# Landmark attention: token-to-landmark scores by 32-row parts of the array, in pairs

**Profile.** The page is one execution under the profiler, slowest core; times in us unless marked ns, Lnnn a source line. Parts: engine busy times, 40 slices in busy tenths (PEclk is TensorE's granted clock), DMA queues, the critical chain, the costliest instruction groups (busy, mean ns, idle before and its releaser), DMA issues. The chain is left out here.

```text
span 1164.0 us, 18626 instructions
## 1 busy us (share of the span) xinstructions
PE 817.8 (70%) x6284; PEld 688.1 (59%) x6284; DVE 558.5 (48%) x1679; ACT 428.4 (37%) x1104; POOL 453.7 (39%) x456
## 2 busy tenths in 40 slices
PE   5799999999996877765656656246557656676560
PEld 4687555896774766654555556235446446566560
DVE  4756856776757466543322222175654323222224
ACT  2675456543543554411233333224212113333330
POOL 4200400356204554454054555431545513545554
PEclk9899899998997999877887888668657778777875
DMA  9999993004004000011222222220101102222215
GB/s 235 219 214 214 214 209 77 4 4 129 17 2 127 1 27 26 33 38 37 50 77 76 79 76 66 99 105 1 33 30 40 42 27 79 79 75 75 76 47 196
DMA packets 125756, 94.72 MB, mean 81 GB/s; under 512 B 10496, under 2 KB 116480, under 8 KB 125664
## 3 DMA queue, kind: packets, MB, share of 16 engines
q1 hardware_dynamic: 113472, 71.19, 25.9%
q0 software_dynamic: 10176, 21.65, 5.1%
q10 hardware_dynamic: 2016, 0.69, 0.3%
HBM read 34.12 MB, written 59.38 MB: 80 GB/s over the span
## 5 line engine op out<-in xcount | busy, mean ns | idle before, releaser
L726 POOL DMA_INDIRECT expert_rows<-y,goal x190 | 182.5, 960 | 229.2 <-ACT y L760 180.6
L479 POOL DMA_INDIRECT sorted_rows<-rows_x,row_of x128 | 126.6, 989 | 103.0 <-DVE row_of L544 66.5
L838 PE MATMUL banks<-routed_high,t_high 128*128 x192 | 72.3, 377 | 109.3 <-DVE t_low L778 103.3
L838 PEld LDWEIGHTS banks<-routed_high,t_high 128*128 128x128 f32 x192 | 48.3, 251 | 121.3 <-issue 121.3
L1012 ACT ACTIVATE ys<-banks,wtab 128x128 f32<-128x128 f32 x256 | 73.3, 372 | 73.2 <-PE banks L1125 43.5
L778 DVE TENSOR_TENSOR t_low<-banks,t_high 128x512 fp32r<-128x512 f32 x48 | 33.2, 692 | 124.3 <-ACT t_high L737 117.7
L795 DVE TENSOR_TENSOR h<-sg,banks 128x512 f32<-128x512 f32 x48 | 33.0, 688 | 124.2 <-ACT sg L744 70.2
L1125 PE MATMUL banks<-w,hT 128*128 128x128 f32 x512 | 74.3, 291 | 24.8 <-DVE hT L1056 24.6
L423 PE MATMUL banks<-x_high,w_high 128*128 128x512 f32 x192 | 90.4, 471 | 0.0
L1125 PEld LDWEIGHTS banks<-w,hT 128*128 128x128 f32 x512 | 70.8, 205 | 32.9 <-DVE hT L1056 28.9
L760 ACT ACTIVATE y<-banks,part 128x128 f32<-128x128 f32 x192 | 54.9, 369 | 73.7 <-remote 37.4
(11 more groups left out here) (307 smaller groups left out, 1961.8 us busy)
## 6 DMA issues: line engine op xcount, KB each, us to landing
sorted_rows<-zeros SPq DMA_DIRECT2D x32, 1120.0 KB, 17.2
tile<-sorted_rows SPq DMA_DIRECT2D x192, 70.0 KB
routed_low<-in_ffn_w SPq DMA_DIRECT2D x8, 512.0 KB, 3.8
w<-in_ffn_w SPq DMA_DIRECT2D x20, 192.0 KB, 5.7
expert_rows<-y,goal POOLq DMA_INDIRECT x190
routed_down<-in_ffn_w SPq DMA_DIRECT2D x8, 256.0 KB, 5.5
sorted_rows<-rows_x,row_of POOLq DMA_INDIRECT x128
r_home<-expert_rows SPq DMA_DIRECT2D x2, 1024.0 KB, 5.7
```

Source lines behind the costliest of these rows:

```text
L479: POOL.indirect_dma_start(sorted_rows, bass.IndirectOffsetOnAxis(self.row_of[:, g, 4 * part + t:4 * part + t + 1], 0), rows_x[:, 4 * g + t ...
L726: POOL.indirect_dma_start(expert_rows, bass.IndirectOffsetOnAxis(goal[:, 4 * q + i:4 * q + i + 1], 0), y[q % 6][:, i * P:(i + 1) * P], Non ...
L838: PE.matmul(ps, t_high[q % 2][:, rows], routed.high[:, w, :].rearrange("p o c -> p (o c)"), start=True, stop=False)
```

**Starting point.**

| | before |
|---|---|
| median of 3 runs | 1167.66 us (1160.41 to 1168.77) |
| profiled execution, its own time | 1165.27 us |
| its span | 1164.0 us |
| busy: TensorE matmul, weight load | 817.8 us (70%), 688.1 us (59%) |
| busy: VectorE, ScalarE, GpSimd | 558.5, 428.4, 453.7 us |
| mean granted TensorE clock | 0.827 |

**Task.**

```python
q = q / scale
k_lm = k.reshape(Bb, H, m, Nn // m, hd).mean(axis=-2)
q_lm = q.reshape(Bb, H, m, Nn // m, hd).mean(axis=-2)
kernel1 = jax.nn.softmax(jnp.einsum('bhnd,bhmd->bhnm', q, k_lm), axis=-1)
...
SV = kernel1 @ iterative_inv(kernel2) @ (kernel3 @ v)
SV = SV.transpose(0, 2, 1, 3).reshape(Bb, Nn, C)
out = SV @ w_proj
```

**Modification.** A tile's scores become four matmuls of 32 rows and 256 columns, each part having four heads and a bank of its own (banks 0 to 3, half of each used). A half of the scores is a pair of parts. VectorE reads a half from two banks. The E1 transposes move from banks 3 and 4 to 4 and 5, the values from bank 5 to 6, and the transpose of sv from bank 6 to bank 4, which it shares with the first half of the E1 transposes; two waits keep these apart.

```diff
--- before.py
+++ after.py
@@ -1237,6 +1237,10 @@
             def product(b):
                 return banks[:, 2 * b:2 * b + 2, :].rearrange("p g (k c) -> p (g k) c", c=P)
 
+            def half1(h):
+
+                return banks[:, 2 * h:2 * h + 2, 0:4 * M].rearrange("p g (k m) -> p g k m", m=M)
+
             def item(i):
 
                 k = PAIRS[i % NK]
@@ -1365,13 +1369,13 @@
                         if t > 1:
                             SCL.wait_ge(*sv_mm(t - 1))
                         SCL.copy(E1T[t % 2][:, 4 * h:4 * h + 4, :],
-                                 bank[3 + h][:, :].rearrange("p (k t) -> p k t", t=P)).then_inc(*t1_ready.inc)
+                                 bank[4 + h][:, :].rearrange("p (k t) -> p k t", t=P)).then_inc(*t1_ready.inc)
 
                 def evict_sv(t):
                     SCL.wait_ge(*svT_mm(t + 1))
                     if t > 1:
                         SCL.wait_ge(*pr_mm(t - 1))
-                    SCL.copy(svT[t % 2][:, :], bank[6][:, 0:P]).then_inc(*svT_ready.inc)
+                    SCL.copy(svT[t % 2][:, :], bank[4][:, 0:P]).then_inc(*svT_ready.inc)
 
                 for n in range(NT + 3):
                     if n < NT:
@@ -1500,16 +1504,16 @@
 
                 def softmax1(t):
                     for h in range(2):
-                        i = 2 * t + h
-                        DVE.wait_ge(*s1_mm(i + 1))
+                        scores, most = half1(h), m1[h][:, :].rearrange("p (g k) -> p g k", k=4)
+                        DVE.wait_ge(*s1_mm(2 * t + h + 1))
                         if t > 1:
                             DVE.wait_ge(*t1_mm(2 * t - 2))
-                        DV(DVE.tensor_reduce(out=m1[h][:, :], in_=pv(bank[i % 3]), axis=AX, op=ALU.max))
-                        DVE.tensor_tensor(E1[t % 2][:, h * 512:(h + 1) * 512].rearrange("p (k m) -> p k m", m=M),
-                                          pv(bank[i % 3]), m8(m1[h][:, :]), ALU.subtract).then_inc(*e1_in.inc)
+                        DV(DVE.tensor_reduce(out=most, in_=scores, axis=AX, op=ALU.max))
+                        DVE.tensor_tensor(E1[t % 2][:, h * 512:(h + 1) * 512].rearrange("p (g k m) -> p g k m", k=4, m=M),
+                                          scores, most.unsqueeze(3).broadcast_to([P, 2, 4, M]), ALU.subtract).then_inc(*e1_in.inc)
 
                 def divide1(t):
-                    o = bank[5][:, 0:NK * WC].rearrange("p (k c) -> p k c", c=WC)
+                    o = bank[6][:, 0:NK * WC].rearrange("p (k c) -> p k c", c=WC)
                     DVE.wait_ge(*sv_mm(t + 1))
                     if t > 1:
                         DVE.wait_ge(*svT_mm(t - 1))
@@ -1659,21 +1663,26 @@
                 PE.wait_ge(*KB_ready(B))
 
                 def scores1(t):
+
                     b = t // TB
                     for h in range(2):
-                        i = 2 * t + h
-                        if i > 2:
-                            PE.wait_ge(*e1_in(i - 2))
-                        PE.matmul(bank[i % 3][:, :], qT[:, t * P:(t + 1) * P], KB[:, b, h * 512:(h + 1) * 512],
-                                  start=True, stop=True).then_inc(*s1_mm.inc)
+                        if t:
+                            PE.wait_ge(*e1_in(2 * t + h - 1))
+                        for g in (2 * h, 2 * h + 1):
+                            rows = slice(32 * g, 32 * g + 32)
+                            last = PE.matmul(bank[g][:, 0:4 * M], qT[rows, t * P:(t + 1) * P], KB[rows, b, 4 * M * g:4 * M * (g + 1)],
+                                             start=True, stop=True)
+                        last.then_inc(*s1_mm.inc)
 
                 def transpose1(t):
                     PE.wait_ge(*e1_ready(2 * t + 2))
+                    if t > 2:
+                        PE.wait_ge(*svT_ready(t - 2))
                     for h in range(2):
                         if t:
                             PE.wait_ge(*t1_ready(2 * t - 1 + h))
                         for k in range(4):
-                            last = PE.transpose(bank[3 + h][:, k * P:(k + 1) * P], E1[t % 2][:, (4 * h + k) * P:(4 * h + k + 1) * P], ident[:, :])
+                            last = PE.transpose(bank[4 + h][:, k * P:(k + 1) * P], E1[t % 2][:, (4 * h + k) * P:(4 * h + k + 1) * P], ident[:, :])
                         last.then_inc(*t1_mm.inc)
 
                 def values1(t):
@@ -1682,14 +1691,16 @@
                     if t:
                         PE.wait_ge(*sv_ready(t))
                     for k in range(NK):
-                        last = PE.matmul(bank[5][:, k * WC:(k + 1) * WC], E1T[t % 2][:, k, :], WB[:, b, k, :], start=True, stop=True)
+                        last = PE.matmul(bank[6][:, k * WC:(k + 1) * WC], E1T[t % 2][:, k, :], WB[:, b, k, :], start=True, stop=True)
                     last.then_inc(*sv_mm.inc)
 
                 def transpose_sv(t):
                     PE.wait_ge(*sv_ready(t + 1))
-                    if t:
+                    if t + 2 < NT:
+                        PE.wait_ge(*t1_ready(2 * t + 5))
+                    else:
                         PE.wait_ge(*svT_ready(t))
-                    PE.transpose(bank[6][:, 0:P], sv[t % 2][:, :], ident[:, :]).then_inc(*svT_mm.inc)
+                    PE.transpose(bank[4][:, 0:P], sv[t % 2][:, :], ident[:, :]).then_inc(*svT_mm.inc)
 
                 def output(t):
                     PE.wait_ge(*svT_ready(t + 1))
```

**Effect.** The edit cost 2.0% of the run time.

The changed kernel took 1187.4 us (median of 10 runs, 1182.08 to 1194.76) against 1164.64 us for the kernel before on the same chip (10 runs, 1157.66 to 1169.9): a ratio of 1.0199, 95% interval 1.0166 to 1.0232. It is slower by about 23 us, or 2%. The profiled execution took 1186.22 us.

A forecast was written before the change was run, and what follows sets the result against it. TensorE was taken to set the stage's pace, 4.67 us a tile; the ring of waits adds 0.4 us in 12 rounds (5 us), first scores come about 1 us earlier: plus 4 us, predicted 1171.5 us, range 1164 to 1181.

The forecast's parts named there:

- The slight loss forecast: Whole kernel: plus 4 us; faster by over 1% 0.06, within 1% 0.77, slower by over 1% 0.17.
- TensorE would be about 90% busy: TensorE in this stage: about 90% busy, the share at which the clock was 1.00, so no fall of the clock.
- The ring of waits: Three engines in one chain per tile: 5.0 to 5.1 us against 4.67, 0.4 us more in 12 rounds, 5 us.
- The scores: A tile's score matmuls on TensorE: about 1.1 us against 1.88, some 0.8 less; alone 16 x 0.8 = 13 us.
- The way to the other side: Eviction done before TensorE's wait: VectorE's 3.75 us a tile sets the pace, time near 1155 us; no separate chance.

The follow-up runs named there:

- E1: Not a run or kernel: data in the kernel whose transposes TensorE makes in each tile and ScalarE evicts; no measured time or ratio belongs to it.

**Why the prediction was wrong.**

**The main cause.** The change lost about 2% because it made TensorE run its tiles at 1.2 GHz instead of 2.4. For 64 us TensorE was busy without a break at a granted clock of 0.50, and a tile took 7.01 us against 4.67; nine such tiles lose 21 us, the whole difference of the spans. What makes the kernel lose its clock again and again is the new wait of TensorE's transpose of sv for ScalarE's eviction. Two runs on one chip differ in nothing but ScalarE's order; both have the scores by 32-row parts and a warm start (five full-array matmuls behind the scores of the first three tiles, results unread). With the wait left in, the kernel took 1167.91 us, a ratio of 1.0212 to the kernel before, and the clock fell within 2 us of the first such wait, of 1.33 us. With the evictions put ahead of the exponentials, so that the wait was over before TensorE came to it, it took 1129.24 us, a ratio of 0.9886, with the clock at 1.00 and 3.74 us a tile. Of these 38.7 us the wait's own time is about 15 us by an estimate (4.99 against 3.74 us a tile, in twelve tiles); the rest goes with the clock. Without the warm start the other order brought the ratio from the changed kernel's 1.0199 to 0.9928 on another chip. What made the loss long is the form of the passes: with the waits but full 128-row passes the clock came back after single tiles (0.93 on average, ratio 1.0158).

The first fall in the changed kernel, at 280 us, is not explained by this wait, which comes up only after 284 us. At half clock the tiles take 7.01 us with the wait and without it, so there the wait changes nothing; it counts each time that the clock has come up.

**The slight loss forecast (plus 4 us, range 1164 to 1181): too small.** The direction was right, the size was not: 23 us. That the sign came out is in part luck, as the forecast loss was the time of the waits, and in the slow tiles that made the loss TensorE did not wait.

**The step that failed: "TensorE would be about 90% busy, the share at which the clock was 1.00, so I expect no fall of it".** The share was taken from the stage of kernel3's scores, where 31.52 of 35 us were busy at a clock of 1.00. A busy share did not carry over. In the changed kernel TensorE was busy for 64.00 of 64 us at 0.50, and with 32-row passes one after the other for 133.45 of 134 us. The Trainium skill, "TensorE: Matmul & The Clock Gate", Part 1, says that the throttled state is the default and that activity releases it. The trace agrees for the start of the kernel before, where the clock rose at about 272 us, behind full-array score passes issued without a gap from 267.21 us on; it does not agree if activity is read as the busy time of a profile. The same page, under "HAM oscillation", describes a matmul kernel whose clock falls again at each tile's wait for a DMA of about 3 to 5 us. The run with the warm start and the wait agrees in kind, but not in the length of the wait: TensorE was idle for 1.33 us, and later for 0.75 and 0.26 us, and each time the clock was at 0.50 soon after.

**The ring of waits: right, and nearly the right size.** The forecast had one chain through three engines: VectorE's softmax of tile n, ScalarE's exponentials, its eviction of tile n-1, TensorE's transpose of sv, the next scores. It was to take 5.0 to 5.1 us a tile, and 4.99 was measured at full clock. That tile, the first with the wait, has no output projection between the transpose of sv and the scores yet, though, which the forecast had counted; with 128-row passes and the same waits the first such tile took 5.22 us and the next, with a projection, 5.45. The forecast stopped at the ring's price in time (0.4 us a tile) and did not ask what 1.3 us of idle TensorE in a tile does to the clock. In the changed kernel's slow tiles the ring does not bind: at half speed TensorE comes to the wait after the eviction, so a list of waits there shows nothing of the cause.

**The scores: right in kind, undersized.** About 1.1 us a tile was forecast for the scores at full clock, from a case where two parts run together; they took 0.71, against 1.88 before. All four parts ran together and not two and two: a half of a tile by itself took 0.70 us as well (at 275.84 us in the run with the warm start and the wait). The Trainium skill, "TensorE: Matmul & The Clock Gate", Part 3, says that matmuls on different row groups run at the same time, and the trace agrees: 0.71 us for eight passes that took 1.89 us with 128 rows. At full clock, with the evictions put ahead, this brought a tile from 4.67 to 3.74 us.

**The way to the other side: real, but not this kernel's.** A forecast of 1155 us stood for the case that the eviction is done before TensorE needs it, with VectorE's 3.75 us a tile as the pace. Putting the evictions ahead and starting warm gave just that: 3.74 us a tile, and 11.6 us less than the kernel before on the same chip.

**Why the wait was there.** The four parts of the scores take four banks where three served, so the transpose of sv had to share a bank with the transposes of E1. The Trainium skill, "TensorEngine Tiling (Array Packing)", Gotcha 1: PSUM Pressure, says that row tiles go to different banks and that software must keep them apart. No run here puts two parts into one bank; the price of the fourth bank here was one wait across three engines.

**What stays open.** In the changed kernel the clock rose at 276 us, 4 us later than before, and fell by 280. The late rise came after a wait of 1.51 us on VectorE before the second tile's scores, which the smaller number of score buffers brings; the fall came after 0.26 us of idle TensorE, where the kernel before kept its clock through 0.56 us. That the passes of 32 rows make this difference is likely, but neither wait was tried by itself. The longest of the ten runs with the evictions put ahead, without a warm start, had the first 46 us of the stage at 0.50 too. Why a low stretch ends when it does (at 312 us in that run, at 344 in the changed kernel, not before the last tile in another) wasn't settled. Nor was ScalarE's other order put into the kernel before, so its own share in the faster runs is not known.

**What to carry to other kernels.**

Where TensorE sets the pace, price a new wait twice: the idle time itself, and what the tiles cost if the granted clock falls after it (here an estimated 15 us of the 38.7 us that the wait cost in all, and the rest). Look at the granted clock by stretch before looking for waits: a TensorE that is busy all the time at 0.50 shows no wait and is still the loss. Here the 32-row passes paid only where the clock held (3.74 us a tile at 1.00, 7.01 at 0.50, against 4.67 before), so make the bank sharing that they bring wait on an event that is long past, here by putting the evictions ahead of the exponentials.

**What was not expected of the hardware.**

TensorE stayed at 0.50 for 134 us in which it was recorded as busy for 133.45 us, with score passes of 32 rows; with 128 rows, the same waits and as many passes and columns, it was at 0.93 on average. Four extra full-array passes in each tile (2.93 us at half clock) did not bring the clock up before about 327 us. And once up, 32-row passes held it at 1.00 for 56 us, up to the last tile's scores, where the evictions were put ahead and TensorE hardly waited (0.48 us at most).
